# Six layer norms of a decoder kernel: roots by exponent and logarithm, one scaling instruction per batch, and 4-bit weights prepared one block earlier

## The chip, the core and the metric

The kernel runs on one core of one Trainium2 chip. The core has five engines with an instruction stream each: TensorE (PE in the rows, its weight loads PEld), VectorE (DVE), ScalarE (ACT), GpSimd (POOL) and SyncE (SP, which issues DMAs here). They meet at semaphores. The metric is the device time of one execution in microseconds.

## The reference

`x` is `[32, 128, 128]` float32: 32 batches, 128 tokens, 128 channels. Six sublayers are added to it one after the other, each on a layer norm of `x`:

```python
x = x + time_mix(layernorm(x))          # has two affine layer norms of its own
x = x + attention0(layernorm(x), ctx)   # 16 heads, causal
x = x + experts(layernorm(x))           # 8 experts, top 2
x = x + state_space(layernorm(x))       # has two affine layer norms of its own
x = x + attention1(layernorm(x), ctx)
x = x + quantised_ffn(layernorm(x))     # 4-bit weights, 16-bit activations

def _layernorm(x, axis=-1, eps=1e-05):
    m = jnp.mean(x, axis=axis, keepdims=True)
    v = jnp.var(x, axis=axis, keepdims=True)
    return (x - m) / jnp.sqrt(v + eps)

def lpbq_dequant(w):                    # of the last sublayer, BLOCK = 32
    wb = w.reshape(O, I // BLOCK, BLOCK)
    s = jnp.maximum(jnp.max(jnp.abs(wb), axis=-1, keepdims=True) / 7, 1e-12)
    return (jnp.clip(jnp.round(wb / s), -8, 7) * s).reshape(O, I)
```

## The kernel before

`x` stays in SBUF for the whole run, tokens on the partitions and (batch, channel) along the free side. Each sublayer is one block of the program, and all engines meet between two blocks. A block goes over the 32 batches in four iterations of eight (`NIT` = 4), each in two halves `p` of four batches (`CH` = 4), so a half is a tile of 128x512.

**The norms** all come from the class `Norm`. There are eight: n1 (the outer norm and the first inner norm of the time mix in one, `double`), n2 (the second inner norm of the time mix), one in each attention, one for the experts, n4 (`double`) and n5 in the state space, and one for the quantised feed-forward (`whole`). Each has these parts:

- `vector_stats` (L174 to L198) on VectorE. `bn_stats` on each batch (L183) and eight small instructions that make the mean and the variance plus epsilon (called veps), for batches 0 to 15 and then for 16 to 31. Where the block before has taken the statistics as it finished `x` (`take_stats`, L301; so for the first attention, the experts and the feed-forward), only the small ones are left. The second attention and the state space take their own.
- `pool_pass` (L200 to L223) on GpSimd: the power -1/2 of veps, one instruction per half of the batches (L211); a `double` norm has three small steps and a second power behind it (L217 to L223). GpSimd runs its program in order, so these instructions stand ahead of what else it does in the block.
- `vector_scale` (L225 to L250) on VectorE, per iteration and half: subtract the mean (L242) and multiply by the root (L245), each one `tensor_tensor` of 128x512 whose second operand is the row of 32 values, broadcast over the channels. A `double` norm writes that to `xl`, which is kept, and multiplies by a second root into `hn` (L250). `vector_scale_whole` (L252 to L260) does eight batches an instruction, and takes the largest absolute value.
- `tensor_turn` (L273 to L282): TensorE transposes `hn` (L281) into PSUM. `scalar_turn` (L284 to L295): ScalarE copies it to `hT`. VectorE may overwrite a half of `hn` when its transposes of the iteration before are done.

**Around the norms.** In each attention, GpSimd adds the output bias to `x` (L916, 128x1024, once per iteration, after the step `centred1`, the second subtraction), and ScalarE makes the queries (L1005). Then come the copy `k_hi` of the keys on ScalarE (L1017), the rest `k_lo` on VectorE (L968), and the attention's steps: ScalarE rounds the queries (L1023), GpSimd makes their rest (L938) and masks keys per head (L925, L927), TensorE multiplies (L1102), VectorE takes the maximum (L973). In the second attention the keys are those that the first one made, so L1017 needs nothing from its own block.

In the experts' block, SyncE loads 32 pieces of weights into four buffers, ScalarE rounds each (L1360, L1369) and GpSimd makes the rest (L1258), behind the norm's powers on GpSimd. VectorE works out the routing after the norm, and TensorE begins the experts at L1440 when the routing and the pieces are there. In the state space, GpSimd adds a bias to all of `xl` (L1535) when n4's last scaling is done, while VectorE begins the convolution (L1561, L1563, L1565).

**The quantised feed-forward** starts on VectorE with seven instructions on the weights, a `[128, 1152]` part of `mem.pack` (L1854 to L1860, called `quantise` below), each waiting for the one before. Their result `wq` is transposed on TensorE (L2004). The norm is next on VectorE, then the largest absolute value of all of the norm's output, on which every later step depends.

ScalarE has one table of functions loaded at a time. The loads stand where a new set is first needed: at the start of each attention (L996), and by itself before L1616 at the start of the state space, for instance.

## Time and profile before

| | us |
|---|---|
| three runs | 1496.04, 1496.28, 1499.47 (median 1496.28) |
| the profiled execution | 1496.32 |
| its span, first to last instruction | 1494.5 |

The mean granted clock of TensorE is 0.856 of full speed. The blocks begin at about 13.8 (time mix), 273 (first attention), 498 (experts), 929 (state space), 1104 (second attention) and 1300.8 us (quantised feed-forward). Times in the timelines are microseconds from the start of the span; a row stands for one instruction or, with xN, for N in a row, and its last part says how long the engine had been idle before and what it had waited for. A row of a stretch gives its bounds and its length, then the busy time of TensorE, of its weight loads, of VectorE, ScalarE and GpSimd (instructions in brackets), the granted clock, the share of the DMA engines and GB/s. An instruction can start before the one ahead of it has ended, so the distance of two starts is less than a duration.

### The profile page before, as it was taken

The page shows a single profiled execution, that of the slowest core. Times are in us where ns is not written, and L with a number is a line of the kernel's source. Part 1 is how long each engine was busy: PE and PEld are TensorE (multiplying, and loading weights), DVE is VectorE, ACT ScalarE, POOL GpSimd, SP SyncE. Part 2 cuts the span into 40 slices and gives each one's busy share as a digit, 9 for nine tenths or more (in the row PEclk, how much of TensorE's full clock was granted, in tenths as well). Part 3 has the DMA queues.
Part 4 walks back from the last instruction along what each step waited for, and adds up shares of the span by engine and source line. Part 5 has one row for each costly group of instructions (what it writes and reads, how often), then busy time and mean ns, then how long its engine had stood idle before and what let it go on. Part 6 is the DMA issues. An engine that isn't in the chain of part 4 may idle for free. (4 is left out here: it accounts for less than half of the span.)

```text
span 1494.5 us, 26382 instructions
## 1 busy us (share of the span) xinstructions
PE 1044.7 (70%) x8170; PEld 768.3 (51%) x8170; DVE 1095.1 (73%) x1496; ACT 892.8 (60%) x1359; POOL 432.1 (29%) x430
## 2 busy tenths in 40 slices
PE   1712089769999559999999997553555999749006
PEld 1301057546666338888888886323332777524006
DVE  5999977536666568888888887869556677667894
ACT  1522155447777558888888885463224888627773
POOL 4166500425656630000000000545124667310000
PEclk9955579889999679999999999786777999959557
DMA  3000000111100210000000000000010111000001
GB/s 133 0 0 0 0 1 0 36 38 36 32 22 18 68 47 1 0 0 0 0 0 0 0 0 1 0 0 0 0 40 0 36 36 35 2 0 0 0 0 56
DMA packets 33693, 23.85 MB, mean 16 GB/s; under 512 B 1721, under 2 KB 32473, under 8 KB 33498
## 3 DMA queue, kind: packets, MB, share of 16 engines
q1 hardware_dynamic: 33336, 20.14, 4.9%
q10 hardware_dynamic: 290, 2.85, 0.5%
q8 instruction: 38, 0.62, 0.2%
q14 instruction: 29, 0.24, 0.1%
HBM read 10.80 MB, written 2.10 MB: 9 GB/s over the span
## 5 line engine op out<-in xcount | busy, mean ns | idle before, releaser
L1432 PE MATMUL psum<-experts_split 128*128 128x512 f32 x512 | 203.8, 398 | 2.4 <-DVE experts_split L1346 2.4
L1335 DVE TENSOR_TENSOR x_norm<-x_norm,psum 128x1024 f32<-128x1024 f32 x128 | 156.2, 1221 | 62.9 <-ACT x_norm L1392 54.2
L1433 PE MATMUL psum<-experts_split 128*128 128x512 f32 x512 | 200.4, 391 | 0.0
L1434 PE MATMUL psum<-experts_split 128*128 128x512 f32 x512 | 200.3, 391 | 0.0
L1392 ACT ACTIVATE x_norm<-psum,pack 128x512 f32<-128x512 f32 x256 | 174.0, 689 | 43.5 <-PE psum L1434 42.8
L973 DVE TENSOR_REDUCE attention<-psum 128x16 f32<-128x1232 f32 x64 | 92.2, 1441 | 105.5 <-PE psum L1102 105.5
L1346 DVE TENSOR_TENSOR experts_split<-x_norm,experts_split 128x1024 fp32r<-128x1024 f32 x128 | 155.3, 1222 | 0.2
L1397 ACT ACTIVATE experts_split<-x_norm 128x1024 fp32r<-128x1024 f32 x128 | 135.2, 1062 | 16.9 <-DVE x_norm L1335 16.7
L1051 ACT ACTIVATE attention<-psum 128x512 f32<-128x512 f32 x192 | 110.9, 595 | 36.2 <-PE psum L1109 35.6
L1109 PE MATMUL psum<-pack,attention 128*128 128x128 f32 x768 | 113.2, 284 | 6.7 <-ACT attention L1051 1.5
L1125 PE MATMUL psum<-attention 128*32 128x128 f32 x3072 | 111.9, 279 | 6.3
L1529 POOL MEMSET state_space<- 128x32 f32 x1 | 0.2, 157 | 389.7 <-SPq L1524 389.7
L1432 PEld LDWEIGHTS psum<-experts_split 128*128 128x128 f32 x512 | 96.8, 189 | 25.1 <-DVE experts_split L1346 3.6
L1433 PEld LDWEIGHTS psum<-experts_split 128*128 128x128 f32 x512 | 96.6, 189 | 21.7 <-issue 1.7
L1434 PEld LDWEIGHTS psum<-experts_split 128*128 128x128 f32 x512 | 96.6, 189 | 20.3
L1032 ACT ACTIVATE attention<-attention 128x1232 f32<-128x1232 f32 x64 | 78.9, 1232 | 42.7 <-DVE attention L976 42.6
L1109 PEld LDWEIGHTS psum<-pack,attention 128*128 128x128 f32 x768 | 83.5, 142 | 30.5 <-issue 16.3
L976 DVE TENSOR_TENSOR attention<-psum,attention 128x1232 f32<-128x1232 f32 x64 | 92.2, 1441 | 2.9
L1125 PEld LDWEIGHTS psum<-attention 128*32 128x32 f32 x3072 | 74.3, 110 | 37.6 <-ACT attention L1051 23.7
L292 ACT ACTIVATE hT<-psum,pack 128x512 f32 (+1 forms) x32 | 24.4, 776 | 107.0 <-PE psum L281 106.0
L686 PE MATMUL psum<-pack,time_mix 128*128 128x128 f32 x64 | 15.0, 428 | 92.4 <-DVE time_mix L550 92.4
L931 POOL TENSOR_TENSOR attention<-attention 128x384 f32<-128x384 f32 x64 | 64.3, 1005 | 37.3 <-PE psum L1125 37.2
(286 smaller groups left out, 2237.5 us busy)
## 6 DMA issues: line engine op xcount, KB each, us to landing
pack<-in_pack ACTq DMA_DIRECT2D x1, 2716.0 KB
attention<-attention SPq DMA_DIRECT2D x16, 154.0 KB
attention<-kv SPq DMA_DIRECT2D x16, 154.0 KB
out<-x_res SPq DMA_DIRECT2D x8, 256.0 KB, 2.3
x_norm<-in_w_fc SPq DMA_DIRECT2D x12, 128.0 KB, 2.2
x_norm<-in_w_proj SPq DMA_DIRECT2D x12, 128.0 KB, 2.2
attention<-in_ctx_tokens SPq DMA_DIRECT2D x8, 154.0 KB
attention<-attention SPq DMA_DIRECT2D x8, 104.0 KB
```

Source lines behind the costliest of these rows:

```text
L973: dve.tensor_reduce(by_group(mx[:, n % 2].unsqueeze(2))[:, :, :, 0], scores, AX.X, ALU.max).then_inc(d.sem, 1)
L976: dve.tensor_tensor(by_group(shifted[:, n % 2]), scores, by_group(mx[:, n % 2].unsqueeze(2).broadcast_to([128, H, S])), ALU.subtract).then ...
L1051: act.activation(pT[:, k], bank(4 + (NK * n + k) % 2), ACT.Copy).then_inc(af.sem, 1)
L1109: last = pe.transpose(bank(4 + (NK * n + k) % 2)[:, grp * T:(grp + 1) * T], prob[:, n % 2, grp * GS + 128 * k:grp * GS + 128 * k + 128], m ...
L1125: last = pe.matmul(bank(6 + n % 2)[rows, at:at + T], lhs[:, k, rows], pT[:, k, grp * T:(grp + 1) * T], start=(k == 0), stop=(k == NK - 1))
L1335: dve.tensor_tensor(g, g, bank(4 + e % 2).unsqueeze(1).broadcast_to([128, 2, W]), ALU.mult).then_inc(dw.sem, 1)
L1346: dve.tensor_tensor(hid_lo[:, e % 2, 2 * h:2 * h + 2], g, f(hid_hi[:, e % 2, 2 * h:2 * h + 2]), ALU.subtract).then_inc(dw.sem, 1)
L1392: act.activation(hid[:, e % 2, k], bank(k), ACT.Gelu_apprx_tanh, bias=mem.col("b_fc", e * 4 + k)).then_inc(ag.sem, 1)
L1397: act.activation(hid_hi[:, e % 2, 2 * h:2 * h + 2], hid[:, e % 2, 2 * h:2 * h + 2], ACT.Copy).then_inc(ah.sem, 1)
L1432: pe.matmul(out, w_hi, x_lo, start=start, stop=False)
L1433: pe.matmul(out, w_lo, x_hi, start=False, stop=False)
L1434: return pe.matmul(out, w_hi, x_hi, start=False, stop=stop)
```

## The change

- **Statistics.** The small instructions handle all 32 batches at once, after the last `bn_stats`, and only then is anything else done with them.
- **Roots.** `pool_pass` is gone. ScalarE makes Exp(-0.5 Ln(veps)) in two instructions of 128x32 (`scalar_seed`), and VectorE improves that with one Newton step, three instructions of 128x32 that wait for each other. A `double` norm has three more small instructions, a second seed, a second Newton step and a product of both roots.
- **Scaling.** The difference and the product are one `tensor_scalar` per batch, 128x128, with mean and root as two scalars per partition read at addresses held in registers. That is 8 instructions an iteration in place of 4 of 128x512 (`whole`: in place of 2 of 128x1024, and the maximum stays), and 16 in place of 6 for a `double` norm, those for `hn` ahead of those for `xl`.
- **Waits.** The bias addition of the attention on GpSimd waits for `scaled1` in place of `centred1`; that of the state space for `kept1`, the last write of `xl`.
- **Tables.** The set with Ln and Exp is loaded at the start of the time mix and at the end of the time mix, the experts and the state space.
- **Second attention.** `k_hi` on ScalarE moves to the block's start, ahead of the seed. The seven weight instructions move from the start of the feed-forward to VectorE behind `k_lo` here, and write in place.
- **Feed-forward.** TensorE's transposes no longer wait for the weights, as they stand one block earlier.

```diff
 def vector_stats(self, dve):
...
+        newton(rs[:, 1, :], rs[:, 0, :], "seed", "y", "half", "root")
+        if self.double:
+            dve.tensor_tensor(tmp[:, 2, :], rs[:, 3, :], rs[:, 1, :], ALU.mult).then_inc(d.sem, 1)
+            after("inner")
+            dve.tensor_tensor(tmp[:, 3, :], tmp[:, 2, :], rs[:, 1, :], ALU.mult).then_inc(d.sem, 1)
+            after("variance")
+            dve.tensor_scalar(rs[:, 4, :], tmp[:, 3, :], EPS, None, ALU.add).then_inc(d.sem, 1)
+            newton(rs[:, 2, :], rs[:, 4, :], "seed2", "y2", "half2", "root2")
+            dve.tensor_tensor(rs[:, 2, :], rs[:, 2, :], rs[:, 1, :], ALU.mult).then_inc(d.sem, 1)
...
+            dve.wait_ge(g.sem, g.done(0, seeded))
+            dve.tensor_tensor(tmp[:, 0, :], out, out, ALU.mult).then_inc(d.sem, 1)
+            after(y)
+            dve.scalar_tensor_tensor(tmp[:, 1, :], tmp[:, 0, :], -0.5, veps, ALU.mult, ALU.mult).then_inc(d.sem, 1)
+            after(half)
+            dve.scalar_tensor_tensor(out, tmp[:, 1, :], 1.5, out, ALU.add, ALU.mult).then_inc(d.sem, 1)
...
-    def pool_pass(self, pool):
...
-            root = pool.tensor_tensor(rs[:, 1, at], rs[:, 0, at], half, ALU.pow)
...
+    def scalar_seed(self, act):
...
+                act.activation(out, veps, ACT.Ln).then_inc(g.sem, 1)
+                act.wait_ge(g.sem, g.done(0, ln))
+                act.activation(out, out, ACT.Exp, scale=-0.5).then_inc(g.sem, 1)
...
+    def scaled(self, dve, out, b, root):
...
+        return dve.tensor_scalar(out, self.src[:, at, :].rearrange("p a c -> p (a c)"), m.mean[:, at], m.rs[:, root, at],
+                                 ALU.subtract, ALU.mult)
...
     def vector_scale(self, dve, it):
...
-            dve.tensor_tensor(first(p), chunk(self.src, it, p), wide(m.mean, p), ALU.subtract).then_inc(d.sem, 1)
...
-            dve.tensor_tensor(first(p), first(p), wide(m.rs[:, 1], p), ALU.mult).then_inc(d.sem, 1)
...
+            for j in range(CH):
+                last = self.scaled(dve, m.hn[:, p, j, :], (it * 2 + p) * CH + j, 2 if self.double else 1)
+            last.then_inc(d.sem, 1)
...
 attention_block, VectorE:
             dve.wait_ge(k_split, 1)
             dve.tensor_tensor(k_lo, kT, k_hi, ALU.subtract).then_inc(k_split, 1)
+            if not causal:
+                quantise_weights(dve, mem, ws, weights_made)
...
 attention_block, GpSimd:
-                pool.wait_ge(norm.dve.sem, norm.dve.done(it, "centred1"))
+                pool.wait_ge(norm.dve.sem, norm.dve.done(it, "scaled1"))
...
 attention_block, ScalarE:
-            act.preload_act_table_set("natural_log_exp_and_others")
+            if not context:
+                act.activation(k_hi.bitcast(F32R), kT, ACT.Copy).then_inc(k_split, 1)
+            norm.scalar_seed(act)
...
 quantised_ffn_block, TensorE:
-            pe.wait_ge(wd, 7)
-            wflat = wq.rearrange("p n k -> p (n k)")
+            wflat = mem.mat("gate", 0, 9 * C)
```

**VectorE, the scaling loop of n2** in the time mix (`time_mix` is the tile that holds `hn` here, `x_norm` the source; ISA and REGISTER_ALU are the sequencer's work on addresses). Before, one iteration:

```order
L242 ISA
L242 REGISTER_ALU
L242 TENSOR_TENSOR time_mix<-x_norm,mean 128x512
L236 REGISTER_ALU
L242 ISA
L242 REGISTER_ALU
L242 TENSOR_TENSOR time_mix<-x_norm,mean 128x512
L244 ISA
L245 ISA
L245 TENSOR_TENSOR time_mix<-time_mix,rs 128x512
L244 REGISTER_ALU
L245 ISA
L245 TENSOR_TENSOR time_mix<-time_mix,rs 128x512
```

And now, the first half of one iteration:

```order
L231 ISA x2
L231 TENSOR_SCALAR time_mix<-x_norm,mean,rs 128x128
L231 ISA x2
L231 TENSOR_SCALAR time_mix<-x_norm,mean,rs 128x128
L231 ISA x2
L231 TENSOR_SCALAR time_mix<-x_norm,mean,rs 128x128
L231 ISA x2
L231 TENSOR_SCALAR time_mix<-x_norm,mean,rs 128x128
L238 REGISTER_ALU
```

The four wide instructions of an iteration have become eight narrow ones, each behind two register instructions of its own.

**VectorE, second attention,** end of the norm's loop to the first steps of the attention (`x_norm<-kv,attention` is `k_lo`). Before:

```order
L269 REGISTER_ALU
L269 COMPARE_AND_BRANCH
L968 TENSOR_TENSOR x_norm<-kv,attention 128x2464
L973 TENSOR_REDUCE attention<-psum 128x16
L976 TENSOR_TENSOR attention<-psum,attention 128x1232
L973 TENSOR_REDUCE attention<-psum 128x16
```

And now:

```order
L265 REGISTER_ALU
L265 COMPARE_AND_BRANCH
L985 TENSOR_TENSOR x_norm<-kv,attention 128x2464
L805 TENSOR_REDUCE attention<-pack 128x36
L806 TENSOR_SCALAR attention<-attention 128x36
L807 RECIPROCAL attention<-attention 128x36
L808 TENSOR_TENSOR pack<-pack,attention 128x1152
L809 TENSOR_SCALAR pack<-pack 128x1152
L810 TENSOR_SCALAR pack<-pack 128x1152
L811 TENSOR_TENSOR pack<-pack,attention 128x1152
L992 TENSOR_REDUCE attention<-psum 128x16
```

The seven weight instructions have come between `k_lo` and the first maximum.

**ScalarE, second attention,** end of the block before to the queries' loop (`attention<-kv` is `k_hi`). Before, its start:

```order
L1524 UNCONDITIONAL_BRANCH
L992 UNCONDITIONAL_BRANCH
L996 ACT_TABLE_LOAD
L1008 UNCONDITIONAL_BRANCH
L1008 ISA
```

and further down, after the loop:

```order
L1005 ACTIVATE attention<-psum 128x512
L1008 REGISTER_ALU
L1008 COMPARE_AND_BRANCH
L1017 ACTIVATE attention<-kv 128x2464
L1023 ACTIVATE scores_split<-attention 128x512
```

And now:

```order
L1691 ACT_TABLE_LOAD
L1546 UNCONDITIONAL_BRANCH
L1011 UNCONDITIONAL_BRANCH
L1016 ACTIVATE attention<-kv 128x2464
L223 ACTIVATE rs<-rs 128x32
L225 ACTIVATE rs<-rs 128x32
L1029 UNCONDITIONAL_BRANCH
L1029 ISA
```

The table load has gone into the block before, and `k_hi` from behind the loop to the start, ahead of the two seeds.

## Rows read from the trace of the kernel before

**Rows 1.** Busy time, share of the span and instructions of each engine, from the page
```profile
PE 1044.7 (70%) x8170; PEld 768.3 (51%) x8170; DVE 1095.1 (73%) x1496; ACT 892.8 (60%) x1359; POOL 432.1 (29%) x430
```

**Rows 2.** One stretch: busy us of each engine, granted clock, DMA share, GB/s
```profile
1300.00:1330.00 30.00, 3.13 (x12) 2.36 (x12) 23.45 (x41) 2.79 (x5) 5.96 (x3) 0.53 0.00 0
```

**Rows 3.** Timeline of VectorE, first norm (start, duration, engine, line, operation, idle before)
```profile
17.95 3.18 DVE L183 BATCH_NORM_STATS2 bn<-x_res 128x6 f32<-128x128 f32 x16
...
25.33 1.38 DVE L242 TENSOR_TENSOR x_norm<-x_res,mean  x2 [3.06 <-POOL rs L223]
...
40.66 0.14 DVE L483 TENSOR_SCALAR time_mix<-time_mix 128x1 f32<-128x1 f32 x1
```

**Rows 4.** Timeline of VectorE, second norm of the time mix
```profile
186.11 1.29 DVE L242 TENSOR_TENSOR time_mix<-x_norm,mean 128x512 f32 x2 [0.56 <-DVE rs L198]
...
199.51 0.69 DVE L565 TENSOR_TENSOR time_mix<-hT 128x512 f32<-128x512 f32 x1
```

**Rows 5.** Experts: timeline of VectorE, then of GpSimd
```profile
498.56 0.19 DVE L188 TENSOR_TENSOR bn_sums<-bn 128x16 f32<-128x16 f32 x1 [0.69 <-PEq L884]
...
503.15 1.29 DVE L242 TENSOR_TENSOR x_norm<-x_res,mean 128x512 f32 x2 [2.59 <-POOL rs L211]
...
517.68 2.34 DVE L245 TENSOR_TENSOR x_norm<-x_norm,rs 128x512 f32<-128x512 f32 x2
...
538.19 0.72 POOL L1258 TENSOR_TENSOR experts_split<-x_norm,experts_split 128x256 fp32r<-128x256 f32 x1 [0.50 <-ACT experts_split L1360]
```

**Rows 6.** State space: timeline of VectorE, then of GpSimd
```profile
942.40 1.29 DVE L242 TENSOR_TENSOR x_norm<-x_res,mean  x2 [3.04 <-POOL rs L223]
...
960.58 7.68 DVE L1563 SCALAR_TENSOR_TENSOR state_space<-state_space,pack  x1 [0.16 <-DVE state_space L1561]
...
969.79 0.75 DVE L1563 SCALAR_TENSOR_TENSOR state_space<-state_space,pack  x1
...
960.04 7.67 POOL L1535 TENSOR_TENSOR x_norm<-x_norm,state_space 128x4096 f32<-128x4096 f32 x1 [9.90 <-DVE state_space L250]
```

**Rows 7.** Timeline of VectorE, second norm of the state space
```profile
1055.92 1.32 DVE L242 TENSOR_TENSOR state_space<-x_norm,mean 128x512 f32<-128x512 f32 x2
```

**Rows 8.** Second attention: timeline of VectorE, then ScalarE
```profile
1116.44 1.29 DVE L242 TENSOR_TENSOR x_norm<-x_res,mean 128x512 f32 x2 [0.57 <-DVE rs L198]
...
1132.51 3.45 DVE L245 TENSOR_TENSOR x_norm<-x_norm,rs 128x512 f32<-128x512 f32 x2
1141.79 2.73 DVE L968 TENSOR_TENSOR x_norm<-kv,attention 128x2464 f32<-128x2464 f32 x1 [5.83 <-ACT attention L1017]
1149.46 1.44 DVE L973 TENSOR_REDUCE attention<-psum 128x16 f32<-128x1232 f32 x1 [4.94 <-PE psum L1102]
...
1139.51 2.25 ACT L1017 ACTIVATE attention<-kv 128x2464 fp32r<-128x2464 f32 x1
```

**Rows 9.** Timeline of VectorE, start of the feed-forward block
```profile
1300.79 1.35 DVE L1854 TENSOR_REDUCE ffn<-pack 128x36 f32<-128x1152 f32 x1 [0.88 <-PEq L884]
...
1307.29 0.19 DVE L188 TENSOR_TENSOR bn_sums<-bn 128x16 f32<-128x16 f32 x1
...
1311.73 1.22 DVE L258 TENSOR_TENSOR x_norm<-x_res,mean  x1 [2.47 <-POOL rs L211]
...
1327.32 0.16 DVE L1812 TENSOR_REDUCE ffn<-ffn 128x1 f32<-128x4 f32 x1
```

**Rows 10.** VectorE by line and shape, quantised feed-forward (count, busy us, mean ns)
```profile
L1891 DVE TENSOR_SCALAR ffn<-ffn 128x1024 f32<-128x1024 f32 x12 | 7.8, 684 | 3.8 <-ACT ffn L1969 3.8
L1920 DVE TENSOR_SCALAR ffn<-ffn 128x1536 f32<-128x1536 f32 x8 | 7.6, 952 | 2.7 <-ACT ffn L1993 2.7
```

**Rows 11.** The line L1561 by instruction: count, ns (min/median/max)
```profile
L1561 DVE TENSOR_SCALAR state_space<-state_space,pack x8: 534/540/546, 959.9 to 986.1; - x8
```

**Rows 12.** Second attention: the line L242 by instruction, VectorE's sequencer (DVEq)
```profile
L242 DVEq FUSED_REGOPS  x8: 93/99/105, 1116.2 to 1131.7; - x8
```

**Rows 13.** Timeline of ScalarE in the experts' routing
```profile
533.88 0.23 ACT L1377 ACTIVATE x_norm<-x_norm 128x32 f32<-128x32 f32 x1 [2.51 <-DVE x_norm L1297]
```

## What I expect the change to do to the time

> **What bounds the kernel now.** I read the page first, to see that no engine bounds the whole: VectorE is busy 73% and TensorE 70% of the span [rows 1]. So a saving counts only where its engine is the one that the others wait for. I then took the stretches around the norms; the clearest is the one from 1300 us on, where VectorE is busy 23.5 of 30 us and TensorE 3.1 [rows 2]. There VectorE's chain is the time. Last I read the timelines of VectorE in each norm for two things: what it waits for between statistics and scaling, and how long the four iterations take.
>
> It waits for GpSimd's powers, 2.5 to 3.1 us, in n1, the experts, n4 and the feed-forward [rows 3, 5, 6, 9]. In n2 and the second attention the wait is hidden: the first scaling starts 0.56 and 0.57 us after the last small step [rows 4, 8]. The first attention's norm paces nothing (its loop waits for the keys and values of the context), and I book 0.1 us lost there.
>
> **Price of a new scaling instruction.** No row has a 128x128 `tensor_scalar` with two scalars, so it is put together. 128x1536 takes 952 ns and 128x1024 takes 684 [rows 10]: 0.523 ns an element. Down to 128 elements that is 0.684 - 896 x 0.000523 = 0.215 us, without scalars. 128x512 with two scalars takes 540 ns [rows 11], where the same slope gives 416 without: 0.124 for the two. Together 0.34 us. Instructions overlap: one L245 of a pair starts some 0.6 us ahead of the other though each lasts 0.69, as the pair's 1.29 shows [rows 4], so 0.09 comes off, and one starts every 0.25 us. The sequencer also has to make two addresses each time, 99 ns apiece [rows 12]; with the gaps and the dispatch that I put at 0.06 us, again 0.257. I take 0.257. The ends: 0.17 us, if the sequencer does with one pair of operations and most of the time is hidden, and 0.54, the 128x512 instruction's own time [rows 11]. The value is nearest to the rows that it is built from, both on this engine and of this operation.
>
> By that, a half of four batches costs 1.03 us against 1.2 for its two wide instructions, and a plain iteration 8 x 0.257 + 0.55 for the loop = 2.6 us. A double one costs 4.15, as 16 narrow ones stand against 6 wide ones.
>
> The Trainium skill (VectorE: DVE Perf Modes, the section on the TRN2 errata) speaks against this edit: each instruction that reads SBUF pays a fixed latency, and tiles should have 512 elements or more. Its cycle formula for an instruction of two elements a cycle, 58 cycles and half the elements at 0.96 GHz, makes 127 ns of this one, an estimate from that page; the sum by it would be some 27 us better than mine if nothing else came to bound the loop.
>
> **The roots.** After the last `bn_stats` come 0.96 us of small steps (rows like that of 498.56 [rows 5], at a pitch of 0.1 free and 0.2 behind a wait; 32 wide costs little more), two seeds at 0.23 us each [rows 13], 0.66 for three Newton steps that wait for each other, and some 0.65 of hand-overs between engines and the loop's entry: 2.55 us. A double norm takes the second half of that again, 4.8 us.
>
> **Sum, norm by norm.**
> - n1: the second half of the statistics can't start before its load, so it ends near 20.5; 4.8 later is 25.3, when the scaling starts today [rows 3]. The loop takes 4 x 4.15 = 16.6 us in place of 40.66 - 25.33 = 15.3. **-1.3 us**, a loss.
> - n2: the start stays near 186.1 [rows 4]. The loop takes 10.6 in place of 13.4. **+2.8**.
> - Experts: the start moves from 503.15 to 498.56 + 2.55, 2.0 us earlier [rows 5]. The loop, 16.8 us today to the end of 517.68's pair, has a pair of L245 at 2.34 in place of 1.28, as GpSimd's L1258 gets in its way; with one us of that left in each of three iterations it takes 4 x 2.6 + 3.2 = 13.6, 3.2 more. GpSimd is rid of 5.9 us of powers ahead of its pieces, so the last of them, 538.19 [rows 5], moves by as much, and the routing on VectorE is last again. **+5.0**, with 0.2 taken off for collisions.
> - n4: the loop there is paced by TensorE and ScalarE, which cover the 16 instructions. What moves is the end of `xl` and with it the bias addition and the 7.7 us in which L1563 stands [rows 6]. **+1.1**.
> - n5: its scaling is interleaved with the feed-forward of the block from 1055.92 on [rows 7]. The first two tiles are chained, 2.2 us together; the others give 0.7 each. **+3.6**.
> - Second attention: scaling starts at 1116.4 as today and ends at 1132.0 in place of 1135.96 [rows 8]. `k_hi`, 2.25 us at 1139.51, is long done by then, so `k_lo` starts at once and ends at 1137.4 in place of 1144.52. Without more, the first maximum would move by as much, 7.1 us, from 1149.46 [rows 8]. But the quantise steps come between. They cost 1307.29 - 1300.79 = 6.5 us [rows 9], and GpSimd's work next to them 1.6 more: 1145.5. **+4.0**, ends +1 (6.5 and all of GpSimd's 3.7 us beside it, in series) and +7.1.
> - Feed-forward: 6.5 us of quantise are gone. From the first small step to the scaling it takes 2.55 in place of 1311.73 - 1307.29 = 4.4, so 1.9 more. An iteration has 8 x 0.257, the maximum's 1.2 and a hand-over, 3.45 in place of 3.9 [rows 9], so 1.8 more. **+10.2**. Nothing covers VectorE in this stretch, and TensorE's transposes start earlier without deciding anything.
>
> Together -1.3 + 2.8 - 0.1 + 5.0 + 1.1 + 3.6 + 4.0 + 10.2 = **25.3 us**. The tables cost nothing: as many loads as today, now at the ends of blocks, where ScalarE waits. The profiled execution took 1496.3, the median of the runs, so the sum is made against that: 1496.3 - 25.3 = **1471.0 us**.
>
> Of the 320 scaling instructions some 208 lie on the path (not the first attention's 32, n4's 64 and half of n5's). So each 0.01 us on the price costs 2.1 us.
>
> **GpSimd beside VectorE.** While GpSimd's L1535 runs, 7.67 us, VectorE's L1563 takes 7.68 in place of 0.75 [rows 6]: an instruction with two tensor inputs is held until GpSimd is done. L245 shows it in each attention's norm, a pair taking 3.45 us in place of 1.28 beside L916 [rows 8]. No row shows a `tensor_scalar` beside a busy GpSimd. I have taken it as held off too, for 2.2 us in each iteration of the second attention. The Trainium skill (GPSIMD Engine Reference, Specifications) says that the interfaces to SBUF are shared and that VectorE's instructions collide if they have two SBUF inputs or run in a mode that takes two ports; at 0.523 ns an element these do more than one element a cycle, so by that page they would be held, as the sum has it.
>
> **Rivals.**
> - *Not held off.* The new instructions have one tensor input. If GpSimd leaves them alone, the second attention's norm takes 2.7 to 3.0 us an iteration in place of 3.9, the experts' 2.7 in place of 3.7, and the first norm `k_lo`. For it speaks that both cases seen have two inputs. Gain 4 to 7 us more, **1466**. Chance 0.17.
> - *Narrow instructions dearer.* Scalars read at register addresses may stop the overlap, 0.34 us each: 208 x 0.083 = 17 us less, **1488**. Chance 0.16.
> - *Slower than before*: the same mechanism further on. The price at which the gain is gone is 0.257 + 25.3/208 = 0.379 us. If the sequencer takes the address registers only when the instruction ahead has finished, an instruction costs its 0.34 and 0.1 of address work, 0.44: 208 x 0.183 = 38 us less, **1509**. It decides from 0.40 on. Against it: L1561, with two scalars and two register operations of 90 ns ahead, shows neither as lost time. Chance 0.06.
> - *The weights cost as much there as here.* The first maximum of the second attention doesn't move or comes later, since each of the wide steps waits for GpSimd's masking in turn: 4 us less, **1475**, up to 1478. Chance 0.1, within the forecast's own spread.
> - *The change does not do what it says*: the chain of three engines in the roots takes 4 us where I have 2.55, as each hand-over costs 0.3 and not 0.1. Seven norms of 1.5 us: 1481. Chance 0.05.
>
> **How the numbers follow.** The forecast's own case, 1465 to 1477, has 0.46; with the weights' case 0.56; the rest as given. I take the range from 1458 (not held off and a price of 0.23) to 1488 (no overlap). This kernel's measurement can tell about 0.3%, 4.5 us, from no change. Faster by more than that, under 1491.8: all but the slower rival and the worse half of the dear one, 0.87. Same: 0.07. Slower: 0.06.
>
> **What would show it.** In the changed kernel's trace: the scaling instruction's start-to-start distance in n2's loop (0.257, and 2.65 us an iteration); 2.55 us from the last `bn_stats` to the first scaling of a plain norm and 4.8 of n1; the same instruction in the second attention beside GpSimd's addition, lasting over 1 us once an iteration if it is held; `k_lo` ending near 1137.4 less what was gained ahead; the seven weight steps lasting 8 us rather than 6.5, and the first maximum 4 us earlier after the block's start than today's 45.3 us (1149.46 - 1104.13); the feed-forward's first small step directly at the block's start, and its L1812's counterpart 16.3 us after it in place of 26.5. I'd be wrong above all if the narrow instruction's distance is over 0.3, or if the blocks that I left out (first attention, the experts' main loop) come out different.

## The result, and the profile after

The changed kernel takes 1471.41 us (median of four runs, 1470.11 to 1474.38) and the kernel before 1496.54 on the same chip. The ratio is 0.9831, with an interval of 0.9811 to 0.9850: 25 us or 1.7% faster. The forecast was 1471.0, with a range from 1458 to 1488. The span of the profiled execution went from 1494.5 to 1468.3 us, which is 26.2.

A total that fits is no proof that its terms do, so I read the terms one by one. The first view is the page, as in [rows 1]:

```profile
span 1468.3 us, 26764 instructions
...
PE 1046.6 (71%) x8170; PEld 764.8 (52%) x8170; DVE 1087.1 (74%) x1654; ACT 898.1 (61%) x1379; POOL 368.1 (25%) x396
```

VectorE's busy time fell by only 8.0 us (1095.1 to 1087.1), and GpSimd's by 64. The span fell by 26, so most of the gain is waiting that is gone.

**The scaling.** The view of the line L231 by instruction, in the stretch of n2 (count, duration in ns as min/median/max, first and last start):

```profile
L231 DVE TENSOR_SCALAR time_mix<-x_norm,mean,rs x28: 345/346/348, 188.0 to 196.8; 128x128 f32 x28
```

0.346 us where the working had 0.34. The timeline of VectorE in n1 and n2 gives the distance of two starts. These rows answer to [rows 3] and [rows 4]:

```profile
20.43 0.22 DVE L183 TENSOR_TENSOR bn_sums<-bn 128x32 f32<-128x32 f32 x1
...
25.71 2.34 DVE L231 TENSOR_SCALAR time_mix<-x_res,mean,rs 128x128 f32 x8 [0.98 <-DVE rs L214]
27.96 2.13 DVE L231 TENSOR_SCALAR x_norm<-x_res,mean,rs  x8
30.02 2.14 DVE L231 TENSOR_SCALAR time_mix<-x_res,mean,rs 128x128 f32 x8
...
42.32 0.15 DVE L475 TENSOR_SCALAR time_mix<-time_mix 128x1 f32<-128x1 f32 x1
```

```profile
185.25 0.22 DVE L183 TENSOR_TENSOR bn_sums<-bn 128x32 f32<-128x32 f32 x1
...
187.97 2.31 DVE L231 TENSOR_SCALAR time_mix<-x_norm,mean,rs 128x128 f32 x8 [0.51 <-DVE rs L203]
190.67 2.30 DVE L231 TENSOR_SCALAR time_mix<-x_norm,mean,rs 128x128 f32 x8 [0.39 <-PE psum L277]
...
198.26 0.69 DVE L557 TENSOR_TENSOR time_mix<-hT 128x512 f32<-128x512 f32 x1
```

In n1 a group of eight takes 2.06 us to the next one (27.96 to 30.02), 0.257 each. In n2 a group lasts 2.31 us, (2.31 - 0.35) / 7 = 0.28 each, and 0.39 us lie between two groups. From the first small step to the first scaling it takes 187.97 - 185.25 = 2.72 us in a plain norm (2.55 forecast) and 25.71 - 20.43 = 5.28 in n1 (4.8 forecast).

**The second attention and the feed-forward.** VectorE's timeline; the rows answer to [rows 8]:

```profile
1095.16 2.74 DVE L978 COPY attention<-rows 1x128 f32<-1x128 f32 x1 [0.51 <-PEq L1546]
...
1108.03 2.32 DVE L231 TENSOR_SCALAR x_norm<-x_res,mean,rs 128x128 f32 x8 [0.52 <-DVE rs L203]
1111.22 3.57 DVE L231 TENSOR_SCALAR x_norm<-x_res,mean,rs 128x128 f32 x8 [0.87 <-PE psum L277]
1115.64 7.83 DVE L231 TENSOR_SCALAR x_norm<-x_res,mean,rs 128x128 f32 x16 [0.85 <-PE psum L277]
1123.39 2.71 DVE L985 TENSOR_TENSOR x_norm<-kv,attention 128x2464 f32<-128x2464 f32 x1
1126.03 1.34 DVE L805 TENSOR_REDUCE attention<-pack 128x36 f32<-128x1152 f32 x1
...
1133.17 2.04 DVE L811 TENSOR_TENSOR pack<-pack,attention 128x1152 f32<-128x1152 f32 x1
1135.24 1.44 DVE L992 TENSOR_REDUCE attention<-psum 128x16 f32<-128x1232 f32 x1
```

The scaling waits for TensorE twice, and its second group of eight lasts 3.57 us where the first took 2.32. The seven weight steps run from 1126.03 to 1135.21 (1133.17 + 2.04), 9.2 us where they took 6.5 at the start of the feed-forward, and the first maximum starts behind the last of them without a gap. GpSimd's timeline shows what they met:

```profile
1119.41 2.44 POOL L933 TENSOR_TENSOR x_res<-x_res,attention 128x1024 f32 x1 [2.07 <-DVE x_norm L231]
1123.66 4.66 POOL L933 TENSOR_TENSOR x_res<-x_res,attention 128x1024 f32 x1 [1.81 <-DVE x_norm L231]
1128.27 1.30 POOL L955 TENSOR_TENSOR scores_split<-attention,scores_split 128x512 fp32r<-128x512 f32 x1
```

In the feed-forward the norm starts the block, as [rows 9] did with the weights:

```profile
1286.08 0.22 DVE L183 TENSOR_TENSOR bn_sums<-bn 128x32 f32<-128x32 f32 x1 [0.97 <-PEq L902]
...
1288.69 0.91 DVE L231 TENSOR_SCALAR x_norm<-x_res,mean,rs  x3 [0.41 <-DVE rs L203]
...
1303.03 0.16 DVE L1830 TENSOR_REDUCE ffn<-ffn 128x1 f32<-128x4 f32 x1
```

**The ledger.** The lead is the time of a mark in the profile before, less its time in the profile after. A stretch's gain is the growth of the lead.

| stretch, up to the mark | before | after | lead | gain | forecast |
|---|---|---|---|---|---|
| n1: `time_mix` step behind the norm | 40.66 | 42.32 | -1.66 | -1.7 | -1.3 |
| n2: L565, after it L557 | 199.51 | 198.26 | +1.25 | +2.9 | +2.8 |
| rest of time mix and first attention: experts' first small step | 498.56 | 498.52 | +0.04 | -1.2 | -0.1 |
| experts' routing: first expert on TensorE | 539.75 | 534.83 | +4.92 | +4.9 | +5.0 |
| experts' main loop: GpSimd's first MEMSET of the state space | 928.60 | 923.08 | +5.52 | +0.6 | 0 |
| start of the state space: first `bn_stats` of n4 | 930.87 | 923.71 | +7.16 | +1.6 | 0 |
| n4: first step of the convolution (L1561, after it L1581) | 959.88 | 953.55 | +6.33 | -0.8 | +1.1 |
| the rest, up to n5's statistics | 1047.47 | 1041.79 | +5.68 | -0.7 | 0 |
| n5, up to the second attention's first copy | 1103.88 | 1095.16 | +8.72 | +3.0 | +3.6 |
| second attention's first maximum | 1149.46 | 1135.24 | +14.22 | +5.5 | +4.0 |
| its 64 steps: first instruction of the feed-forward block | 1300.79 | 1286.08 | +14.71 | +0.5 | 0 |
| feed-forward's norm: L1812, after it L1830 | 1327.32 | 1303.03 | +24.29 | +9.6 | +10.2 |
| the rest, to the end of the span | 1494.5 | 1468.3 | +26.2 | +1.9 | 0 |

Seven of the thirteen terms are within 0.6 us of the forecast. The second attention's was too small by 1.5. In the state space the total hides two misses: n4 did not gain 1.1 us, it lost 0.8, and the start of the block, booked at nothing, gained 1.6. There the rows show ScalarE's table load, before and then after:

```profile
928.85 1.28 ACT L1616 ACT_TABLE_LOAD   x1 [6.33 <-PEq L1241]
930.87 3.19 DVE L183 BATCH_NORM_STATS2 bn<-x_res 128x6 f32<-128x128 f32 x16 [0.34 <-issue]
...
959.88 0.54 DVE L1561 TENSOR_SCALAR state_space<-state_space,pack  x1
```

```profile
917.03 1.28 ACT L1427 ACT_TABLE_LOAD   x1
923.71 6.28 DVE L178 BATCH_NORM_STATS2 bn<-x_res 128x6 f32<-128x128 f32 x32
...
953.55 0.54 DVE L1581 TENSOR_SCALAR state_space<-state_space,pack  x1
```

Before, VectorE's first step of the block waited 2.22 us for ScalarE, which loaded its table for 1.28 of them. The change puts that load into the end of the experts' block, and the wait is 0.94.

Two more stretches that were booked at nothing moved by -1.2 and +1.9. They are no work of VectorE. The stretches of 5.5 us directly behind n2 (the same instructions, shifted; busy times, granted clock, DMA share and GB/s as in [rows 2]) show it, before and then after:

```profile
199.50:205.00 5.50, 5.48 (x16) 3.12 (x15) 4.91 (x8) 4.38 (x6) 0.00 (x0) 0.73 0.00 0
```

```profile
198.30:203.80 5.50, 5.16 (x11) 2.50 (x11) 4.87 (x8) 3.67 (x5) 0.00 (x0) 0.56 0.00 0
```

Behind n2 the granted clock was 0.73 before and is 0.56 after, and the lead of 1.25 us is gone when TensorE's products there are done. At the other end it is the reverse. Five microseconds of the feed-forward's first six products, which start at 1333.32 before and at 1308.95 after:

```profile
1333.00:1338.00 5.00, 4.68 (x6) 2.08 (x7) 1.87 (x3) 1.47 (x3) 0.00 (x0) 0.50 0.00 0
```

```profile
1309.00:1314.00 5.00, 5.00 (x11) 2.42 (x12) 2.23 (x4) 1.48 (x3) 0.00 (x0) 0.66 0.00 0
```

0.50 before, 0.66 after. The two levels are 1.2 and 2.4 GHz, and TensorE had been nearly idle for 30 us before (3.1 us busy, [rows 2]) and for some 20 after. The six take 5.48 us in one and 4.55 in the other. That is 0.9 of the 1.9 us, and it can't be put down to the change. In the eleven profiles read below (ten experiments and a repeat of the changed kernel) the same six took 4.43 to 5.48 us, and not in the order of the time for which TensorE had done hardly any products. The two ends are the powers on GpSimd, after 23.5 us of that, and the version with statistics in the state space, after 19.9:

```profile
1317.21 4.43 PE L2033 MATMUL psum<-ffn 128*128 128x512 f32 x6 [0.78 <-ACT ffn L1960]
```

```profile
1297.40 5.48 PE L2027 MATMUL psum<-ffn 128*128 128x512 f32 x6 [0.78 <-ACT ffn L1954]
```

### The profile page after: what moved, and what is told of

Its sections match the earlier page's. It is cut to its first block and busy times, and to the rows that moved or that the text cites. A ratio compares the mean times of both kernels' runs of the same rounds, so it can differ in the third digit from the quotient of the medians.

```text
span 1468.3 us, 26764 instructions
## 1 busy us (share of the span) xinstructions
PE 1046.6 (71%) x8170; PEld 764.8 (52%) x8170; DVE 1087.1 (74%) x1654; ACT 898.1 (61%) x1379; POOL 368.1 (25%) x396
## 5 line engine op out<-in xcount | busy, mean ns | idle before, releaser
L1053 ACT ACTIVATE attention<-attention 128x1232 f32<-128x1232 f32 x64 | 78.9, 1232 | 45.7 <-DVE attention L995 45.6
L231 DVE TENSOR_SCALAR x_norm<-x_res,mean,rs (+1 forms) x192 | 62.3, 392 | 26.6 <-PE psum L277 24.0
```

## The experiments

All times are to be read against the kernel before on the same chip, which took 1498.0 to 1498.7 us there. The changed kernel, run again beside the last two, took 1473.28 us, a ratio of 0.9839 (0.9823 to 0.9854).

**Wide scaling with the new roots.**

```diff
-            for j in range(CH):
-                last = self.scaled(dve, m.hn[:, p, j, :], (it * 2 + p) * CH + j, 2 if self.double else 1)
+            dve.tensor_tensor(first(p), chunk(self.src, it, p), wide(m.mean, p), ALU.subtract).then_inc(d.sem, 1)
...
+            dve.tensor_tensor(first(p), first(p), wide(m.rs[:, 1], p), ALU.mult).then_inc(d.sem, 1)
```

> The changed kernel (1471.4 us) with its scaling put back to two wide instructions of 128x512 per half (three in a double norm); roots, weights and k_hi stay as changed. My theory, in which one narrow instruction starts every 0.26 to 0.28 us: n1 gets about 1.5 us better, n2 3 worse, the experts 2.4, n5 2, the second attention 3.8, the feed-forward 1.8, in all 10 to 12 us worse: 1482. Rival, that the roots and the weights did it all and the narrow instructions nothing: 1470 to 1473.

Measured: 1480.15 us, ratio 0.9885 (0.9869 to 0.9902); span 1477.3, 9.0 over the changed kernel's. By the same marks, n1 is 2.9 us better than in the changed kernel, n2 3.0 worse, the experts up to the first one 2.6, n5 and what is interleaved with it 3.2, the second attention up to its first maximum 1.4, the feed-forward's norm 1.3, and what is behind it 1.3; the other stretches make up for 0.9 of it. So the narrow instruction earns 7 to 9 us in all and loses in n1. In n1 wide scaling starts at 24.87 (the product of the roots falls away too) and a whole iteration takes 3.6 us against 4.1. The second attention is the one place where I was far out, 1.4 for 3.8. One reason is in this run's rows:

```profile
1128.23 1.28 DVE L252 TENSOR_TENSOR x_norm<-x_norm,rs 128x512 f32<-128x512 f32 x2
1129.43 2.71 DVE L995 TENSOR_TENSOR x_norm<-kv,attention 128x2464 f32<-128x2464 f32 x1
```

The run keeps the new wait, by which GpSimd adds the bias behind `scaled1`. In the kernel before the last pair of multiplications took 3.45 us beside that addition [rows 8], and here it takes 1.28; the addition starts 0.27 us behind `k_lo`. The loop lasts 19.5 us in the kernel before, 17.1 here and 15.4 in the changed kernel. So 2.4 of its 4.1 us are there with wide scaling too. I read them as the moved wait's; no run has the new scaling with the old wait. The other reason follows from the run without the bias addition.

**Powers on GpSimd with the new scaling.**

```diff
-                act.activation(out, veps, ACT.Ln).then_inc(g.sem, 1)
-                act.activation(out, out, ACT.Exp, scale=-0.5).then_inc(g.sem, 1)
+            root = pool.tensor_tensor(rs[:, 1, at], rs[:, 0, at], half, ALU.pow)
```

> The changed kernel with its roots put back to GpSimd's powers, statistics in two halves; narrow scaling, weights and k_hi stay as changed. My theory: experts 2 us at the scaling's start and perhaps 1 to 3 more by the pieces behind the powers, feed-forward 1.8, n5 up to 1, n1, n2 and the second attention nothing: 1476 to 1479. Rival, that the chain over three engines costs as much as the powers: 1471 to 1473.

Measured: 1478.01 us, ratio 0.9870 (0.9853 to 0.9886). The marks, in us lost against the changed kernel: n1 1.1 (0.4 of it a later start), n2 0.2, experts up to the first one 1.8, n5 with its feed-forward 1.8, the feed-forward's norm 1.4, the second attention -0.5. The roots are worth some 6 us, most of it in norms in which VectorE had waited for GpSimd's power. (The experts' main loop was 0.9 us longer too, at unchanged code, and n4's norm 1.0; of that below.)

**The weights back in the feed-forward, and k_hi back as well.**

```diff
             for s in (px, pd, sd, od, dd, dx):
                 dve.sem_inc(s.sem, s.credit())
+            quantise_weights(dve, mem, ws, weights_made)
...
-            if not context:
-                act.activation(k_hi.bitcast(F32R), kT, ACT.Copy).then_inc(k_split, 1)
             norm.scalar_seed(act)
```

> The changed kernel with the seven weight instructions back at the start of the feed-forward; k_hi stays early. My theory: 6.5 us lost there and 2.6 won in the second attention, whose first maximum stands directly behind the weights today: 1475. Rival, that the weights lie in time in which VectorE would wait anyway: first maximum unmoved, 1478. Second rival, that they cost their whole 9.2 us there: 1469.

> As the run with the weights in the feed-forward, and k_hi back behind the loop of the queries in the second attention. My theory: k_lo ends 6 us later than with k_hi early, so the first maximum does too: 1481. Rival, that GpSimd's masking and not k_lo paces the start: the same time as that run, 1475.

Measured: 1478.7 us (ratio 0.9874, 0.9858 to 0.9891) with the weights back, 1482.71 (0.9898, 0.9881 to 0.9914) with both. In the first, VectorE's timeline at the start of the attention reads

```profile
1119.43 7.83 DVE L231 TENSOR_SCALAR x_norm<-x_res,mean,rs 128x128 f32 x16 [1.02 <-PE psum L277]
1127.19 2.71 DVE L984 TENSOR_TENSOR x_norm<-kv,attention 128x2464 f32<-128x2464 f32 x1
1135.85 1.44 DVE L989 TENSOR_REDUCE attention<-psum 128x16 f32<-128x1232 f32 x1 [5.95 <-PE psum L1120]
```

The weights are gone from between `k_lo` and the first maximum, and VectorE waits 5.95 us there for TensorE's scores. Counted from the block's first copy the first maximum comes 3.0 us earlier than in the changed kernel. So of the 9.2 us that the weights take in the attention, 6.2 lie in time in which VectorE would have waited, and 3.0 are on the path; in the feed-forward they cost 6.4. The move is worth 3.4 us by the marks, and the ratios say 5 to 6. The time of 1478.7 alone would have spoken for the first rival, that everything is hidden (1478), against my 1475; what decides is the first maximum, which did move, by 3.0 us and not by 9.2. In this profile 3.6 us were lost ahead of the second attention, in code that is the same. With `k_hi` late too:

```profile
1121.35 7.85 DVE L231 TENSOR_SCALAR x_norm<-x_res,mean,rs 128x128 f32 x16 [1.01 <-PE psum L277]
1135.03 2.73 DVE L984 TENSOR_TENSOR x_norm<-kv,attention 128x2464 f32<-128x2464 f32 x1 [5.84 <-ACT attention L1033]
1142.71 1.44 DVE L989 TENSOR_REDUCE attention<-psum 128x16 f32<-128x1232 f32 x1 [4.95 <-PE psum L1118]
```

```profile
1132.75 2.25 ACT L1033 ACTIVATE attention<-kv 128x2464 fp32r<-128x2464 f32 x1
```

`k_hi` starts behind the last query on ScalarE, `k_lo` waits 5.84 us for it, as it did in [rows 8], and the first maximum comes 4.9 us later from the block's start than with `k_hi` early (6 expected; in the medians 4.0). In this order the 5.5 us of the second attention split up: 3.6 for its norm with the moved wait (45.6 us from the first copy to the first maximum in the kernel before, 42.0 here), 4.9 for `k_hi`, and 3.0 off for the weights. `k_hi` was tried only with the weights in the feed-forward.

**No bias addition beside the norm.** GpSimd's addition in the second attention's norm does 4 of 1024 columns, so most of the bias is left out of `x`.

```diff
-                pool.tensor_tensor(x, x, bias.unsqueeze(1).broadcast_to([128, NB, C]), ALU.add).then_inc(gb.sem, 1)
+                    pool.tensor_tensor(x[:, 0:1, 0:4], x[:, 0:1, 0:4], bias[:, 0:4].unsqueeze(1), ALU.add).then_inc(gb.sem, 1)
```

> The changed kernel, with GpSimd's bias addition in the second attention's norm cut from 128x1024 to 128x4 (so most of the bias is left out of x). My theory, that the narrow instructions are held off by GpSimd for about 1.2 us each time: the norm's loop, 15.4 us today from the first scaling to k_lo, goes to 11, and the profile's span is 4 to 5 us shorter. Rival, that the loop is paced by TensorE and ScalarE: loop and span unchanged.

One profiled run has a span of 1467.3 us, 1.0 under the changed kernel's. The view of the line L231 in this stretch in the changed kernel, and the timeline without the addition:

```profile
L231 DVE TENSOR_SCALAR x_norm<-x_res,mean,rs x32: 332/335/2378, 1108.0 to 1123.1; 128x128 f32 x32
```

```profile
1107.39 2.32 DVE L231 TENSOR_SCALAR x_norm<-x_res,mean,rs 128x128 f32 x8 [0.52 <-DVE rs L203]
1110.58 2.30 DVE L231 TENSOR_SCALAR x_norm<-x_res,mean,rs 128x128 f32 x8 [0.87 <-PE psum L277]
1114.99 2.30 DVE L231 TENSOR_SCALAR x_norm<-x_res,mean,rs 128x128 f32 x8 [2.11 <-PE psum L277]
1118.44 2.30 DVE L231 TENSOR_SCALAR x_norm<-x_res,mean,rs 128x128 f32 x8 [1.16 <-PE psum L277]
1120.70 2.72 DVE L988 TENSOR_TENSOR x_norm<-kv,attention 128x2464 f32<-128x2464 f32 x1
```

Both theories had a half. The hold is there: in the changed kernel one instruction takes as much as 2.378 us beside GpSimd's addition, and without the addition all four groups take 2.30 to 2.32. But the loop goes only from 15.4 to 13.3 us, not to 11, as VectorE then waits 2.11 and 1.16 us for TensorE's transposes. Half of the hold lay on top of that wait. It is also the other reason for the run with wide scaling: where TensorE paces the loop, a cheaper scaling gains less than its difference. The first maximum comes 2.8 us earlier after the block's first copy, but the span is only 1.0 us shorter, as the steps behind it and the feed-forward took 1.2 us longer each; a single run can't say more.

GpSimd's last addition shows the hold the other way round. It starts 0.23 us behind `k_lo`, and though it has 4 columns and took 0.20 us each time before, it lasts until `k_lo` has ended:

```profile
1120.93 2.55 POOL L936 TENSOR_TENSOR x_res<-x_res,attention 128x4 f32 x1 [3.25 <-DVE x_norm L231]
```

In the run with `k_hi` late, where `k_lo` comes after it, the same addition at full width takes 2.36 us in place of 4.66.

**VectorE's norm loops written out.**

```diff
         self.vector_begin(dve)
-        with dve.Fori(0, NIT) as it:
+        for it in range(NIT):
```

> The changed kernel with VectorE's norm loops (all but n5's) written out, so that addresses are constants and no register instructions stand between the scalings. Theory that the address work sets the distance: n2's group of eight, 2.23 us start to start today, goes under 2.0 and the loop's 0.4 us between groups go; n2 2 to 3 us better, n1 3, feed-forward 2, in all 7 to 9: 1463. Rival, that the instructions themselves set it (0.34 us less the overlap of 0.09): n1's groups stay at 2.05, n2's go to 2.05, and only the gaps go: 1.5 us in n2, 0.5 in the feed-forward, 2 to 4 in all: 1469.

Measured: 1468.38 us, ratio 0.9796 (0.9780 to 0.9813). VectorE in n2:

```profile
186.24 2.14 DVE L231 TENSOR_SCALAR time_mix<-x_norm,mean,rs 128x128 f32<-128x128 f32 x8
188.64 2.14 DVE L231 TENSOR_SCALAR time_mix<-x_norm,mean,rs 128x128 f32<-128x128 f32 x8 [0.26 <-PE psum L277]
...
195.51 0.69 DVE L557 TENSOR_TENSOR time_mix<-hT 128x512 f32<-128x512 f32 x1
```

With constant addresses a group of eight takes 2.14 us and not less, in n1 just the 2.05 from group to group that it has with registers. So the instruction itself sets the distance, 0.34 less 0.086 of overlap, and the address work adds 0.03 only in a group that starts behind a wait. What the loop costs is its edges: 0.5 us between the last root and the first scaling are gone, and the gap between groups falls from 0.39 to 0.26. The rival has it: n2 gained 1.6 us (1.5 expected), n1 1.2 and the feed-forward's norm 1.4 (0.5 expected).

**A mixed form for the double norms.** Narrow instructions make `xl`, and two wide ones multiply it by the second root.

```diff
+            for p in range(2):
+                for j in range(CH):
+                    b = (it * 2 + p) * CH + j
+                    last = self.scaled(dve, m.xl[:, bass.ds(b, 1), :].rearrange("p a c -> p (a c)"), b, 1)
+                last.then_inc(d.sem, 1)
...
+                dve.tensor_tensor(m.hn[:, p], chunk(m.xl, it, p), second, ALU.mult).then_inc(d.sem, 1)
```

> The changed kernel with the double norms in a mixed form: eight narrow instructions for xl, then two wide ones that make hn from it by the second root. My theory: n1's loop goes from 16.6 to 14.8 us, n4's is paced by TensorE and ScalarE and only starts 2 us later at TensorE, so in n4 0 to 1 us is lost: 1470. Rival, that hn's later start costs as much in both: 1472 to 1473.

Measured: 1470.3 us, ratio 0.9818 (0.9802 to 0.9835), span 1463.7. n1 is 3.2 us shorter by the marks, from its iteration of 3.6 us for 4.15 and from the product of the roots that is no longer needed. n4 lost nothing: from the block's first step (919.45) to the first one behind the norm (948.61) it took 29.2 us, in the changed kernel 30.0 (923.59 to 953.55) and 30.8 in its repeat.

**The weights in the state space.**

```diff
                     dve.tensor_tensor(x, x, chunk(mem.xl, it, p), ALU.add).then_inc(fd.sem, 1)
+                quantise_weights(dve, mem, ws, weights_made, it)
                 for p in range(2):
```

> The changed kernel with the seven weight steps cut into four parts of nine groups, one in each iteration of the state space's feed-forward, where VectorE waits 3.4 to 7 us for TensorE and GpSimd is idle. My theory: nothing lost there, the second attention's first maximum 3.0 us earlier after the block's start, as in the run that had the weights in the feed-forward, and the feed-forward as in the changed kernel: 1468.5. Rival, that the steps delay the additions and so TensorE's next tile by 2 us an iteration: 1472 or more.

Measured: 1471.44 us, ratio 0.9830 (0.9813 to 0.9846), no better than the changed kernel. VectorE in the first and last iteration:

```profile
1064.03 0.69 DVE L1625 TENSOR_TENSOR x_res<-x_res,psum 128x512 f32 x1 [4.52 <-PE psum L1736]
...
1092.79 0.69 DVE L1625 TENSOR_TENSOR x_res<-x_res,psum 128x512 f32<-128x512 f32 x1 [0.93 <-PE psum L1736]
```

Each iteration does nine of the 36 groups of weights. The steps are covered: behind each group VectorE still waits, 4.52 us in the first iteration and 0.93 in the last, and the stretch is as long as in the changed kernel within 0.2 us. The first maximum comes 2.3 us earlier from the block's start. At the start of the feed-forward 1.5 of that are left, at the end 0.5: the first six products there take 5.47 us in place of 4.55, at the lower clock for longer. The gain is in the trace and not in the total. As the same six took 4.43 to 5.48 us in the other profiles, the 0.9 us lost there need not be lost each time.

**All three together, and statistics in the state space as well.** The last one adds

```diff
                     dve.tensor_tensor(x, x, bt(bank(4 + p)), ALU.add).then_inc(fd.sem, 1)
+                    dve.wait_ge(fd.sem, fd.done(it, f"add{p}"))
+                    for j in range(CH):
+                        take_stats(dve, mem, it, p * CH + j)
```

> The changed kernel itself once more, beside the two below on one chip: ratio 0.983 to the kernel before as at first, by either theory.

> The changed kernel with all three of the edits that gained alone: written-out norm loops, mixed form of the double norms, weights in the state space. Ratios of the three alone were 0.9796, 0.9818 and 0.983 beside 0.983 for the changed kernel. My theory, that they take time from different places and add up, with the first maximum 3 us earlier and n1's loop at 13 us or less: ratio 0.977, 7 to 10 us under the changed kernel, 1462. Rival, that the written-out loops and the mixed form pay for the same waits in n1 and n4, and that the lead of the weights is lost again behind the attention: ratio 0.980, 1466.

> As the run with all three, and the statistics of the second attention's norm taken at the end of each iteration of the state space's feed-forward, four batches behind each addition. The 6.3 us of them leave the attention's start; four batches take 0.8 us, hidden behind the first addition of a pair, and behind the second one they hold up the next scaling: 4 x 0.8. My theory: 3 us better than the run with all three. Rival, that each iteration is 1.6 us longer: no gain.

Measured: 1458.85 us with the three, ratio 0.9739 (0.9725 to 0.9752); 14.4 us under the changed kernel beside it, more than the 7 to 10 expected. With the statistics too 1458.8 us, 0.9748 (0.9733 to 0.9763): nothing gained. With the three, n1's iteration has come down to 3.25 us, and the step behind n1 stands at 37.62 where the changed kernel had it at 42.32. Against the repeat of the changed kernel, n1 gives 4.6 us of the 13.8 in the span, n2 1.5, n4's norm 2.9, the second attention up to its first maximum 3.5 and the feed-forward's norm 1.4. n4 is the surplus: it takes 27.7 us from the first `bn_stats` to the convolution, where the mixed form alone had 29.0 and the written-out loops alone 29.9.

In the version with statistics the stretch from n5's statistics to the second attention is 5.5 us longer. 2.9 of them lie between the scalings of the last two iterations (13.7 us for 10.8), 2.2 behind the last scaling and 0.4 ahead. The second attention begins 6.1 us later than without them, and the 6.5 us saved in it are spent. So the rival was right in the total, 5.5 us for its 4 x 1.6, though they are not spread evenly over the iterations. I take it that TensorE waits for the scaling that the additions precede; no run tests it.

**How far one profile can be trusted.** The repeat of the changed kernel has a span of 1471.0 us, 2.7 over the first. The marks place 1.2 of them in the experts' main loop and 0.8 in n4's norm, in code that is the same to the letter. In the twelve profiles that have the changed kernel's code there, the experts' main loop took 388.1 to 389.7 us and the stretch behind the feed-forward's norm 164.9 to 166.7. The stretch from n2 to the experts took 299.8 to 302.0 in the six with the same code. So a stretch's gain is good to a tenth where VectorE's chain makes it, and to some 2 us in these long stretches. For that reason I read the experiments by marks around the edit, and the total only by its interval.

## Why the prediction was right, and where it was not

- **Price of the narrow instruction: right.** Built as 0.34 us of duration and 0.257 of distance; measured 0.335 to 0.346 (medians of the norms) and 0.257 to 0.28. The two reasons that I gave for the distance, overlap and address work, came to the same number; the written-out loops show that the first is the cause. (The pair of 1.29 us in [rows 4] is L242's and not L245's as I wrote; shape and operands are of the same kind.) The sum's figure for the loop, 2.6 us a plain iteration, was 2.69 in n2. The slower rival decided from 0.40 on and the dear one at 0.34, and both are out.
- **Roots: right in kind, 0.2 to 0.5 us short.** 2.72 for 2.55 and 5.28 for 4.8 in n1. This is the difference in n1. In the feed-forward it was 2.61, and the 0.6 us missing there lie in the loop, 3.6 us an iteration for 3.45.
- **n1 a loss, n2 and experts near the forecast.** n1 lost 1.7, and both of its parts did: 0.4 at the start, 1.3 in the loop (16.6 us, as worked out). The experts' 4.9 were right in the sum; its two parts were 1.9 for the start (501.25) and 3 for loop and routing.
- **n4 and the tables: wrong, and hidden by each other.** I had the loop of n4 covered by TensorE and ScalarE and its end 1.1 us earlier. From the first `bn_stats` to the convolution it took 29.8 us in place of 29.0 (30.6 in the repeat), so it lost 0.8 and more. And I had the table loads cost and gain nothing. At the start of the state space ScalarE's load of 1.28 us stood in front of VectorE's first step, and with it moved away the norm starts 1.6 us earlier in its block. No run has the one without the other. The block's sum fits by luck.
- **Second attention: the mechanism right, the size off, 5.5 us for 4.0.** The term that was mis-sized is the collision of `k_lo` with GpSimd's last bias addition. I had VectorE held, and `k_lo` at its end 33.5 us after the block's first copy (1137.4 - 1103.88). It was the other way round: VectorE began first, `k_lo` took its 2.71 us, and GpSimd's addition took 4.66 in place of 2.35 (the row of 1123.66). That is 2.6 us earlier, 30.9. The weight steps then took 9.2 and not 8.1 us, which is 1.1 of it lost again. The loop's length was as booked, 15.4 us for 15.6, but the sum names the scaling alone, and 2.4 of the 4.1 us come with wide scaling too.
- **Held off or not: right.** One instruction with one tensor input lasted 2.378 us beside GpSimd's addition. The Trainium skill (GPSIMD Engine Reference, Specifications) has it so for instructions in a mode of two ports, and the trace agrees. The rival, 1466, is out in its mechanism. Its gain was also too large: without the addition the loop gets 2.1 us shorter, where the rival's 2.7 to 3.0 us an iteration make it 3.4 to 4.6, as TensorE's wait lies under the hold.
- **The rule against small tiles.** The Trainium skill (VectorE: DVE Perf Modes, the section on the TRN2 errata) warns of instructions under 512 elements, and by its formula the prediction estimated 127 ns for this one. Measured were 256 from start to start. The direction of the warning holds, since 128 elements cost 0.256 and four such cost 1.03 against 0.6 for one wide instruction; but the four do the work of two wide ones, difference and product, and so replaced 1.2.
- **Missed: the clock.** I booked nothing for TensorE's granted clock. Between these two profiles the lead of n2 was lost where it fell from 0.73 to 0.56, and 0.9 us were won in the feed-forward's first six products, where it rose from 0.50 to 0.66; the stretch behind the norm gained 1.9 in all. The repeats show how much of it is chance: the same six products took 4.43 to 5.48 us, and the 17 us behind n2 took 16.8 to 18.2 in six profiles with the same code, against 15.8 in the one of the kernel before. So 1.0 us or more of n2's lead was lost in each, and whether the feed-forward gained by the clock is open. The -1.2 and +1.9 nearly cancel, and so do the others: with the attention's 1.5, the table's 1.6, n4's -1.9 and the shortfalls of n5 and the feed-forward's norm the total lands within 1 us of the forecast. That is luck to about 2 us.

## What to carry to other kernels

Price a split or fused instruction by duration less overlap, from a row of the same operation with the same kinds of operands, and check the address work separately: it mattered here only at a loop's edges. Fusing two passes into one instruction per tile pays when the fused ones together take less than both passes (here 1.03 us for 1.2), and where two outputs share an input (the double norms) it is better to fuse the first and keep a wide instruction for the second. Work that is moved is worth what it cost at the old place less what of it sticks out at the new: 6.4 less 3.0 us here. The state space's feed-forward, where VectorE waits and GpSimd is idle, hid them all, though the total did not show it. Look also at what an engine does between a block's start and the first step that the others wait for: a table load of 1.28 us stood there.

## What the runs showed of the hardware

- VectorE and GpSimd can hold off each other, and in these rows whoever began second waited: a narrow `tensor_scalar` took up to 2.378 us beside an addition of GpSimd. GpSimd's addition took 4.66 us in place of 2.35 beside `k_lo`, and its 128x4 one 2.55 in place of 0.20. I had only thought of the first direction. Not every instruction is held: the `tensor_reduce` of the weights ran beside that addition in 1.34 us, as it does without it (1.35, [rows 9]).
- Constant addresses don't bring a narrow VectorE instruction under 0.257 us from start to start; register addresses add 0.02 to 0.03 us each in a group behind a wait.
- TensorE's granted clock at the start of a burst of products differs between profiles of the same code. The feed-forward's first six took 4.43 us after some 23.5 us with hardly a product and 5.48 after 19.9, so a change of 1 us there is not to be read as gained or lost by an edit. The experts' main loop, 0.99 of the clock granted, differed by up to 1.5 us.
